# DLRM interaction tower on one core: a ninth one-hot field, sample pairs of the Gram product side by side in the array, four Gram banks, and a reordered end

## The chip, the cores and the metric

The kernel runs on one NeuronCore of a Trainium2 chip, in float32. The metric is the device time of one execution in microseconds (us). TensorE (PE) multiplies and transposes, its weight loads are shown as an engine of their own (PEld); VectorE is DVE, ScalarE is ACT, GpSimd is POOL, and SyncE (SP) issues the plain DMAs.

## The reference, cut to what matters

```python
# B = 2048 samples, 26 embedding tables of 1000 to 125000 rows x 128, float32
e = stack([tbl_f[ids[:, f]] for f in range(26)], axis=1)           # (B, 26, 128)
combined = concatenate([e, r_dense_x[:, None, :]], axis=1)         # (B, 27, 128)
interact = einsum('bfd,bgd->bfg', combined, combined)              # a 27 x 27 Gram matrix per sample
z = interact[:, TRIU_I, TRIU_J]                                    # its 351 pairs above the diagonal
h = concatenate([z, r_dense_x], axis=1)                            # (B, 479)
h = maximum(h @ W_top1 + b_top1, 0)                                # 512
h = maximum(h @ W_top2 + b_top2, 0)                                # 256
y = h @ W_top3                                                     # (B, 1)
```

## The kernel before, in words

The 2048 samples are 16 tiles of 128 (`TILES`), four tiles to a batch (`BT`, `NB` = 4 batches of `SB` = 512 samples). The embeddings of a tile reach PE in two ways.

**Gathered fields.** 18 of the 26 tables (`GATHERED`) are read by POOL: `gather(t)` (L345) issues one indirect DMA for each field, 128 rows of 512 bytes, into one of `GS` = 2 buffers `gat`. `gather(t)` starts when all transposes of tile t-2 are done (`transposed`, L352). PE turns each field with `transpose_fill` (L385), four fields to a "fill" (`TF` = 5 fills a tile, the last one of 2 fields), and ACT copies each fill into `ct` (`copy_fill`, L562).

**One-hot fields.** The 8 tables of 1000 rows in `ONEHOT` lie in SBUF, each split into a high and a low float32r part (`tab_hi`, `tab_lo`). For each batch and field DVE compares the ids with row numbers and writes 8 one-hot blocks (`build_chunk`, L661, into `ring`), PE multiplies each block by the high and the low part (`onehot_products`, L395, into the bank `prod`), ACT copies the 512 columns out (`copy_products`, L538), and `place_columns` (L548) spreads a tile's share into `ct`. Products of batch b+1 are made during the tiles of batch b: two fields in each tile. For batch 0 the eighth one-hot field is gathered instead, a nineteenth gather in each of the tiles 0 to 3 (L362 to L367).

**Gram product.** `ct` holds four samples side by side, 4 x 32 columns. `gram_chunk` (L436) does 8 such quads to a chunk and `GC` = 4 chunks to a tile: one float32 matmul to a quad, whose stationary operand is all 128 columns and whose moving operand is 4 x 27 columns; a float32 matmul stands in the trace as two weight loads and two matmuls. Only the four 27 x 27 blocks on the diagonal are used. A chunk fills two PSUM banks, and there are two such pairs (`gram`, L201), so chunk n waits until ACT and DVE have copied chunk n-2 (L446 to L448). ACT copies the blocks of samples 0 and 1 of the quads, DVE those of 2 and 3 (both `copy_gram`, L570 and L677), into `z1`.

**Pairs and layers.** `pick_pairs` (L686, DVE) transposes `z1` into `z2`, wraps it round and copies the 351 pairs into `zc`; `turn_pairs` (L473, PE, step "Z") turns them into `zt` by way of the bank `back`; `layer_step` (L494, step "L") does the three layers in blocks of 128 units, for a whole batch as one job, for the last batch as three jobs (tiles 12 and 13, tile 14, tile 15 which is the "tail").

**Order.** PE and ACT walk the same hand-written list of steps, `tile_steps(t)` (L79): T fills, O one-hot products, G Gram chunks, P placing, Z turned pairs, L layer blocks. DVE has its own loop (L719 to L736). In the last tile of a batch (u = 3) the list is T0 T1, a layer block, T2 T3, Z, O6, T4, a layer block, O7, G0, P, G1 to G3 (L119). In the last tile of all (L102) the four first-layer blocks of tile 14 (`E[0:4]`) stand behind the Gram chunks, and its second and third layers (`END`, L128) behind the last Z.

Of the kernel before, what the change touches and what calls it, by code (L numbers as in the profile page):

```python
# [7 lines left out]
P = 128  # L8
B = 2048
D = 128  # L10
NF = 27
DENSE = 26
# [8 lines left out]
ONEHOT = [1, 5, 8, 12, 13, 14, 21, 24]  # L21
# [14 lines left out]
NS = 3  # L36
ND = 1 + NO - NS

COLUMN_OF = GATHERED + ONEHOT[NO - 1:] + ONEHOT[NO - NS:NO - 1] + [DENSE] + ONEHOT[:NO - NS]
# [39 lines left out]
def tile_steps(t):  # L79
# [16 lines left out]
    if t == 0:  # L96
        A = [("O", 0, m) for m in range(NO - 1)]
        S = [("S", m) for m in range(NO - 1)]
# [20 lines left out]
    return T[0:2] + J[5:6] + T[2:4] + Z + O[6:7] + T[4:5] + J[6:7] + O[7:8] + G[0:1] + PL + G[1:4]  # L119
# [8 lines left out]
END = [("Z", TILES - 1), ("L", NB, 2, 0), ("L", NB, 2, 1), ("L", NB, 3, 0)]  # L128
# [26 lines left out]
def order_of(b, m):  # L155

    return NO * b + m - (b > 0)


NP = NO * NB - 1  # L160


def build(nc, dense_t, ids, ids_t, w1, b1, w2, b2, w3, out, tables):
    with ExitStack() as ctx:
# [11 lines left out]
        idx = sb("idx", [P, TILES, 26], I32)  # L176
# [9 lines left out]
        z1 = sb("z1", [P, GROUPS, NF])  # L186
        z2 = sb("z2", [P, NF, PITCH])
        zc = sb("zc", [P, NPAIR])
# [15 lines left out]
        tail_banks += [gram[:, i, 4 * k:4 * k + 4, :].rearrange("p g s -> p (g s)") for i in range(2) for k in range(2)]  # L204
# [43 lines left out]
        def extra(t, c):  # L248

            return 1 if t < BT and c == TF - 1 else 0  # L250

        def extra_rows(t):
            return oh_last[:, 0, t * D:(t + 1) * D]
# [5 lines left out]
        def raw_table(m):  # L259
# [5 lines left out]
            if m < 7:  # L265
                return h1[0:OH_P, 2 * (m - 5):2 * (m - 4), :].rearrange("p m s -> p (m s)")
# [3 lines left out]
        id_rows = idb[0:NO, 0, :, :].rearrange("p r c -> p (r c)")[:, 0:SB]  # L270
        id_rows_f = tab_lo[0:NO, NO - 1, 0:BT, :].rearrange("p k s -> p (k s)")
        pick_row = tab_hi[0:NO, NO - 1, :, :]
        ids_homes = [h2[:, 0, :], h2[:, 1, :], zt[:, 2, :]]

        def spread_ids(m):
            return gram[:, m % 4 // 2, 4 * (m % 2):4 * (m % 2) + 4, :].rearrange("p g s -> p (g s)")

        def products_home(b, m):

            return oh[:, b % 2, 1 + m, :] if m < NO - NS else oh_last[:, (m + 1 - (NO - NS)) % NS, :]  # L280

# [5 lines left out]
        def _(sp):  # L287
            def load_idb(n):
                b, m = divmod(n + 1, NO)
                if n >= NO - 1 + IDB:  # L290
                    sp.wait_ge(built, OH_K * (n - IDB + 1))
# [484 lines left out]
```

## Time and profile before

| what | us |
|---|---|
| median of 3 runs (645.85 to 651.26) | 646.13 |
| the profiled execution | 639.27 |
| its span, first to last instruction | 637.5 |
| PE busy in it | 426.5 |
| POOL busy in it | 285.2 |
| DVE busy in it | 256.6 |
| ACT busy in it | 208.0 |
| mean granted TensorE clock, share of 2.4 GHz | 0.813 |

Busy times overlap, and none comes near the span; so the table alone names no engine that bounds the kernel. The profile has to be read stretch by stretch: who is busy and who waits while POOL issues the gathers of a tile, and while it does not.

### The profile page before, as it was taken

The page shows a single profiled execution, that of the slowest core. Times are in us where ns is not written, and L with a number is a line of the kernel's source. Part 1 is how long each engine was busy: PE and PEld are TensorE (multiplying, and loading weights), DVE is VectorE, ACT ScalarE, POOL GpSimd, SP SyncE. Part 2 cuts the span into 40 slices and gives each one's busy share as a digit, 9 for nine tenths or more (in the row PEclk, how much of TensorE's full clock was granted, in tenths as well). Part 3 has the DMA queues.
Part 4 walks back from the last instruction along what each step waited for, and adds up shares of the span by engine and source line. Part 5 has one row for each costly group of instructions (what it writes and reads, how often), then busy time and mean ns, then how long its engine had stood idle before and what let it go on. Part 6 is the DMA issues. An engine that isn't in the chain of part 4 may idle for free. (4 is left out here: it accounts for less than half of the span.)

```text
span 637.5 us, 5979 instructions
## 1 busy us (share of the span) xinstructions
PE 426.5 (67%) x2219; PEld 334.6 (52%) x2219; DVE 256.6 (40%) x451; ACT 208.0 (33%) x355; POOL 285.2 (45%) x300
## 2 busy tenths in 40 slices
PE   6996167085557949549393791965939478685988
PEld 4765156064445635438263570654726445463987
DVE  7993253172615318146161631714716020302132
ACT  4542033051423315224052431323305232333553
POOL 7877715527172460724617154073452727073000
PEclk9999569577685969869687795897969769695899
DMA  8923112122121211203112121031110202011000
GB/s 225 268 63 98 54 25 55 45 45 55 26 70 30 49 50 34 71 21 63 45 28 68 30 54 38 17 81 28 46 45 14 54 22 54 8 47 29 1 1 1
DMA packets 23204, 32.77 MB, mean 51 GB/s; under 512 B 6643, under 2 KB 16502, under 8 KB 23176
## 3 DMA queue, kind: packets, MB, share of 16 engines
q0 software_dynamic: 9344, 19.16, 11.4%
q1 hardware_dynamic: 13832, 13.24, 8.7%
q8 instruction: 18, 0.29, 0.2%
q14 instruction: 10, 0.08, 0.0%
HBM read 32.36 MB, written 0.01 MB: 51 GB/s over the span
## 5 line engine op out<-in xcount | busy, mean ns | idle before, releaser
L357 POOL DMA_INDIRECT gat<-in_tbl,idx x288 | 279.1, 969 | 293.8 <-PE front L390 161.7
L443 PE MATMUL gram<-ct 128*128 128x108 f32 x1024 | 146.1, 299 | 139.4 <-issue 75.5
L443 PEld LDWEIGHTS gram<-ct 128*128 128x128 f32 x1024 | 138.6, 213 | 148.6 <-issue 80.1
L682 DVE COPY z<-gram 32x216 f32<-32x216 f32 x128 | 49.2, 384 | 327.1 <-remote 204.2
L674 DVE TENSOR_SCALAR ring<-idb,rowid 125x516 fp32r<-125x516 int32 x192 | 132.4, 745 | 36.5 <-remote 20.0
L575 ACT COPY z<-gram 32x216 f32<-32x216 f32 x128 | 42.0, 328 | 226.8 <-remote 167.0
L416 PE MATMUL prod<-ring,tab_hi 125*128 125x512 f32 x240 | 100.9, 420 | 3.5 <-issue 1.2
L418 PE MATMUL prod<-ring,tab_lo 125*128 125x512 f32 x240 | 97.3, 405 | 0.0
L390 PE MATMUL front<-ident,gat 128*128 128x128 f32 x288 | 58.3, 328 | 52.6 <-ACT ct L567 31.3
L390 PEld LDWEIGHTS front<-ident,gat 128*128 128x128 f32 x288 | 43.6, 171 | 71.7 <-issue 69.0
L567 ACT COPY ct<-front 128x512 f32<-128x512 f32 (+2 forms) x80 | 74.7, 992 | 2.5 <-PE front L390 1.8
L416 PEld LDWEIGHTS prod<-ring,tab_hi 125*128 125x128 f32 x240 | 47.3, 197 | 17.2 <-issue 3.3
L418 PEld LDWEIGHTS prod<-ring,tab_lo 125*128 125x128 f32 x240 | 47.2, 197 | 9.7
L546 ACT COPY oh<-prod 128x512 f32<-128x512 f32 x20 | 11.7, 585 | 74.8 <-PE prod L418 41.6
L480 PE MATMUL back<-zt,w1z 117*128 117x512 f32 (+2 forms) x84 | 33.9, 541 | 0.0
L691 DVE STREAM_TRANSPOSE z<-z 128x864 f32<-128x864 f32 x16 | 30.3, 1896 | 0.8
L556 ACT COPY ct<-oh 128x768 f32<-128x768 f32 x16 | 25.0, 1564 | 0.4
L480 PEld LDWEIGHTS back<-zt,w1z 117*128 117x128 f32 x84 | 16.4, 204 | 16.3 <-issue 15.7
L484 PE MATMUL back<-h,w2s 128*128 128x512 f32 (+2 forms) x56 | 24.2, 580 | 0.6 <-ACT zt L585 0.6
L546 ACT COPY oh_last<-prod 128x512 f32<-128x512 f32 x11 | 6.4, 585 | 51.6 <-remote 28.1
L668 DVE TENSOR_SCALAR ring<-h,rowid 125x512 fp32r<-125x512 f32 x40 | 17.6, 506 | 2.3 <-issue 2.3
L595 ACT ACTIVATE h<-back,b1s 128x512 f32<-128x512 f32 (+2 forms) x14 | 8.6, 611 | 26.8 <-PE back L480 23.9
(70 smaller groups left out, 206.3 us busy)
## 6 DMA issues: line engine op xcount, KB each, us to landing
idb<-in_ids_t SPq DMA_DIRECT2D x24, 258.0 KB
gat<-in_tbl,idx POOLq DMA_INDIRECT x288
oh<-in_tbl SPq DMA_DIRECT2D x3, 448.0 KB
oh<-in_dense_t SPq DMA_DIRECT2D x4, 256.0 KB
gat<-in_tbl SPq DMA_DIRECT2D x2, 448.0 KB
h<-in_tbl SPq DMA_DIRECT2D x2, 448.0 KB
w1z<-in_w SPq DMA_DIRECT2D x1, 702.0 KB
w2s<-in_w SPq DMA_DIRECT2D x1, 512.0 KB
```

Source lines behind the costliest of these rows:

```text
L357: nc.gpsimd.indirect_dma_start(out=gat[:, t % GS, i, :], out_offset=None, in_=tables[f][:, :], in_offset=bass.IndirectOffsetOnAxis(ap=idx[ ...
L390: ins = nc.tensor.transpose(front[:, (TF * t + c) % 2, n, :], gat[:, t % GS, col, :], ident[:, :])
L416: nc.tensor.matmul(prod[:, :], tab_hi[0:OH_P, m, k, :], ring[0:OH_P, k, 0:SB], start=(k == 0), stop=False)
L418: nc.tensor.matmul(prod[:, :], tab_lo[0:OH_P, m, k, :], ring[0:OH_P, k, 0:SB], start=False, stop=(k == OH_K - 1)).then_inc(used, 1)
L443: ins = nc.tensor.matmul(gram[:, c % 2, i, 0:SPG * NF].rearrange("p (j f) -> p j f", j=SPG), four.rearrange("p j f -> p (j f)"), four[:, : ...
L480: ins = nc.tensor.matmul(dst, w1z[0:ZP, k, units], zt[0:ZP, k, lo:hi], start=False, stop=(k == ZK - 1))
L556: nc.scalar.copy(ct[:, t % 2, :, :, NG + NS:NF].rearrange("p g j e -> p e j g"), src)
L567: nc.scalar.copy(ct[:, t % 2, :, :, cols.start:cols.start + n].rearrange("p g j f -> p f j g"), src).then_inc(front_free, 1)
L575: ins = nc.scalar.copy(z1[QUAD * j:QUAD * (j + 1), c * CG:(c + 1) * CG, :], gram[QUAD * j:QUAD * (j + 1), c % 2, :, NF * j:NF * (j + 1)])
L674: nc.vector.tensor_scalar(ring[0:OH_P, k, :], idb[0:OH_P, n % IDB, :, 0:IW], rowid[0:OH_P, k:k + 1], None, ALU.is_equal).then_inc(built, 1)
L682: ins = nc.vector.tensor_copy(z1[QUAD * j:QUAD * (j + 1), c * CG:(c + 1) * CG, :], gram[QUAD * j:QUAD * (j + 1), c % 2, :, NF * j:NF * (j ...
L691: nc.vector.transpose(z2[:, :, 0:QUAD], z1[:, :, :].rearrange("p g f -> p f g")).then_inc(z1_turned, 1)
```

## The change

`ONEHOT` gets table 25 as a ninth field, so 17 tables are gathered in each tile; in batch 0 the last two one-hot fields (`NX` = 2) are gathered, 19 gathers in a tile as before. The third O step of a batch's last tile is new; O6 moves ahead of T3 and Z. The ids arrive with 19 columns to a tile instead of 26. The descriptor scratch of POOL's DMAs is set to 8192 bytes, `zc` shares the memory of `z1`, and `tab_hi` and `tab_lo` get a ninth table each. Each Gram matmul becomes two: samples 0 and 1 of a quad with 64 stationary and 2 x 27 moving columns into partitions 0 to 63, samples 2 and 3 into partitions 64 to 127 and the same columns; a chunk now fills one bank, and with four banks chunk n waits for the copies of chunk n-4. In the last tile `E[0:4]` stands before the last fill and `E[4:7]` behind the Gram chunks, and the tail's four matmuls with the dense part of `W_top1` are issued before the last Z.

```diff
-ONEHOT = [1, 5, 8, 12, 13, 14, 21, 24]
+ONEHOT = [1, 5, 8, 12, 13, 14, 21, 24, 25]
-NS = 3
+NS = 4
+NX = 2
+NA = NO - NX
...
     if t == TILES - 1:
-        return T[0:1] + N[4:5] + T[1:2] + N[5:6] + T[2:3] + Z + T[3:4] + N[6:7] + T[4:5] + G + E[0:4]
+        return T[0:1] + N[4:5] + T[1:2] + N[5:6] + T[2:3] + Z + T[3:4] + N[6:7] + E[0:4] + T[4:5] + G + E[4:7]
...
-    return T[0:2] + J[5:6] + T[2:4] + Z + O[6:7] + T[4:5] + J[6:7] + O[7:8] + G[0:1] + PL + G[1:4]
+    return T[0:2] + J[5:6] + T[2:3] + O[6:7] + T[3:4] + Z + T[4:5] + O[7:8] + J[6:7] + O[8:9] + G[0:1] + PL + G[1:4]
...
-END = [("Z", TILES - 1), ("L", NB, 2, 0), ("L", NB, 2, 1), ("L", NB, 3, 0)]
+END = [("Z", TILES - 1)]
...
-        z1 = sb("z1", [P, GROUPS, NF])
+        z1_flat = sb("z1", [P, GROUPS * NF])
+        z1 = z1_flat[:, :].rearrange("p (g f) -> p g f", f=NF)
+
+        zc = z1_flat[:, 0:NPAIR]
-        zc = sb("zc", [P, NPAIR])
...
-        gram = psum("gram", [P, 2, CG, P])
+        gram = psum("gram", [P, 4, SB])
...
+        def gram_bank(n):
+
+            return gram[:, n % 4, 0:CG * 2 * NF].rearrange("p (i f) -> p i f", f=2 * NF)
...
-                if t < BT:
-                    f = ONEHOT[NO - 1]
-                    nc.gpsimd.indirect_dma_start(
-                        out=extra_rows(t), out_offset=None, in_=tables[f][:, :],
+                if t < BT:
+                    for e, f in enumerate(ONEHOT[NA:]):
+                        nc.gpsimd.indirect_dma_start(
+                            out=extra_rows(t, e), out_offset=None, in_=tables[f][:, :],
...
-                if n >= 2:
-                    pe.wait_ge(gram_act, n - 1)
-                    pe.wait_ge(gram_dve, n - 1)
+                if n >= 4:
+                    pe.wait_ge(gram_act, n - 3)
+                    pe.wait_ge(gram_dve, n - 3)
                 for i in range(CG):
-                    four = ct[:, t % 2, c * CG + i, :, :]
-                    ins = nc.tensor.matmul(gram[:, c % 2, i, 0:SPG * NF].rearrange("p (j f) -> p j f", j=SPG),
-                                           four.rearrange("p j f -> p (j f)"), four[:, :, 0:NF], start=True, stop=True)
+                    for h in range(2):
+                        two = ct[:, t % 2, c * CG + i, 2 * h:2 * h + 2, :]
+                        ins = nc.tensor.matmul(gram_bank(n)[64 * h:64 * (h + 1), i, :].rearrange("p (j f) -> p j f", j=2),
+                                               two.rearrange("p j f -> p (j f)"), two[:, :, 0:NF], start=True, stop=True)
...
                 if n == 1:
-                    nc.tensor.matmul(dst, w1d[:, units], oh[:, b % 2, 0, lo:hi], start=True, stop=False)
+                    if columns != TAIL_JOB:
+                        dense_part(bank, columns, m)
...
+            for m in range(M1):
+                if m == 2:
+
+                    pe.wait_ge(gram_act, GC * (TILES - 1) + 2)
+                    pe.wait_ge(gram_dve, GC * (TILES - 1) + 2)
+                dense_part(tail_banks[m], TAIL_JOB, m)
             turn_pairs(TILES - 1)
-            layer_step(NB, 2, 0)
-            layer_step(NB, 2, 1)
...
-    nc = bacc.Bacc("TRN2", target_bir_lowering=False, num_devices=1)
+    nc = bacc.Bacc("TRN2", target_bir_lowering=False, num_devices=1, dynamic_dma_scratch_size=8192)
```

## Rows read from the trace of the kernel before

**Rows 1.** The page: span, busy time of the engines, and GB/s in 40 slices.
```profile
span 637.5 us, 5979 instructions
PE 426.5 (67%) x2219; PEld 334.6 (52%) x2219; DVE 256.6 (40%) x451; ACT 208.0 (33%) x355; POOL 285.2 (45%) x300
...
GB/s 225 268 63 98 54 25 55 45 45 55 26 70 30 49 50 34 71 21 63 45 28 68 30 54 38 17 81 28 46 45 14 54 22 54 8 47 29 1 1 1
```

**Rows 2.** Line 357, the gathers: what POOL waited for before them.
```profile
L357 POOL DMA_INDIRECT gat<-in_tbl,idx x288: 940/944/1785, 3.5 to 580.1; - x144
  PE front L390: 161.7, 10
  PE front L392: 46.7, 3
```

**Rows 3.** Timeline of POOL: start, duration, gather, idle before it.
```profile
213.37 0.95 POOL L357 DMA_INDIRECT gat<-in_tbl,idx  x1 [17.01 <-PE front L390]
215.92 0.95 POOL L357 DMA_INDIRECT gat<-in_tbl,idx  x1 [1.60 <-issue]
217.17 0.95 POOL L357 DMA_INDIRECT gat<-in_tbl,idx  x1 [0.31 <-issue]
...
293.26 0.94 POOL L357 DMA_INDIRECT gat<-in_tbl,idx  x1 [17.66 <-PE front L390]
```

**Rows 4.** Windows on the 13 stretches of gathers: each engine's busy time (instructions), clock.
```profile
174.20:196.30 22.10, 13.37 (x82) 12.03 (x81) 4.65 (x9) 4.40 (x8) 16.92 (x18) 0.79 0.25 64
253.40:275.50 22.10, 9.71 (x67) 8.70 (x67) 2.18 (x4) 4.20 (x7) 16.90 (x18) 0.77 0.28 75
sum 288.90, PE 166.23 PEld 138.04 DVE 52.49 ACT 58.71 POOL 219.88; mean PE 12.79 PEld 10.62 DVE 4.04 ACT 4.52 POOL 16.91
```

**Rows 5.** Windows on three parts of tile 5's cycle: PE, PEld, DVE, ACT, POOL.
```profile
253.40:263.50 10.10, 9.71 (x67) 8.70 (x67) 2.18 (x4) 4.19 (x7) 7.65 (x9) 1.00 0.36 99
263.50:278.20 14.70, 0.01 (x1) 0.00 (x0) 0.00 (x0) 0.01 (x1) 9.35 (x10) 0.57 0.19 49
278.20:293.30 15.10, 13.27 (x61) 10.15 (x61) 13.14 (x23) 7.80 (x14) 0.04 (x1) 0.86 0.10 18
```

**Rows 6.** Timeline of tile 6's gathers: PE, PEld and DVE while they run.
```profile
306.81 0.29 PEld L443 LDWEIGHTS gram<-ct 128*128 128x128 f32 x1 [0.54 <-issue]
306.83 0.75 DVE L674 TENSOR_SCALAR ring<-idb,rowid 125x516 fp32r<-125x516 int32 x1 [1.38 <-issue]
...
307.50 0.34 PE L443 MATMUL gram<-ct 128*128 128x108 f32 x1 [1.06 <-issue]
...
308.24 0.29 PEld L443 LDWEIGHTS gram<-ct 128*128 128x128 f32 x1 [1.14 <-issue]
308.93 0.34 PE L443 MATMUL gram<-ct 128*128 128x108 f32 x1 [1.09 <-issue]
```

**Rows 7.** Timeline of PE: the fourth Gram chunk of tiles 3, 5 and 12.
```profile
192.16 3.72 PE L443 MATMUL gram<-ct 128*128 128x108 f32 x16 [8.67 <-issue]
...
279.21 3.61 PE L443 MATMUL gram<-ct 128*128 128x108 f32 x16 [15.70 <-DVE z L682]
...
547.16 3.72 PE L443 MATMUL gram<-ct 128*128 128x108 f32 x16 [6.37 <-DVE z L682]
```

**Rows 8.** Timeline behind the last gather: Gram chunks of tiles 14 and 15.
```profile
595.50 3.72 PE L443 MATMUL gram<-ct 128*128 128x108 f32 x32
...
602.54 3.72 PE L443 MATMUL gram<-ct 128*128 128x108 f32 x32
...
614.45 7.22 PEld L443 LDWEIGHTS gram<-ct 128*128 128x128 f32 x64 [1.24 <-ACT ct L567]
614.45 7.39 PE L443 MATMUL gram<-ct 128*128 128x108 f32 x64 [1.00 <-ACT ct L567]
```

**Rows 9.** Timeline: the third layer, over four 32-row outputs (330), over one (635).
```profile
330.51 0.62 PE L489 MATMUL back<-h,w3s 128*1 128x128 f32 x16
...
635.12 0.60 PE L489 MATMUL front<-h,w3s 128*1 128x128 f32 x4 [0.46 <-ACT h L595]
```

**Rows 10.** Groups by line and shape: count, busy us, mean ns, idle before.
```profile
L674 DVE TENSOR_SCALAR ring<-idb,rowid 125x516 fp32r<-125x516 int32 x192 | 132.4, 745 | 36.5 <-remote 20.0 <-PE prod L418 10.5 <-issue 4.8
L416 PE MATMUL prod<-ring,tab_hi 125*128 125x512 f32 x240 | 100.9, 420 | 3.5 <-issue 1.2 <-DVE ring L674 1.1 <-ACT oh_last L546 0.7
L418 PE MATMUL prod<-ring,tab_lo 125*128 125x512 f32 x240 | 97.3, 405 | 0.0
```

**Rows 11.** Timeline behind the last Gram chunk: pairs, turned pairs, tile 14's second layer.
```profile
621.88 0.78 DVE L682 COPY z<-gram 32x216 f32<-32x216 f32 x2 [1.00 <-PE gram L443]
...
625.37 0.59 PE L470 MATMUL back<-ident,zc 128*117 128x128 f32 x3
...
626.52 1.16 PE L484 MATMUL back<-h,w2s 128*128 128x128 f32 x8 [0.57 <-ACT zt L585]
```

More of the change, by code:

```diff
@@ L96, in tile_steps @@
     if t == 0:
-        A = [("O", 0, m) for m in range(NO - 1)]
-        S = [("S", m) for m in range(NO - 1)]
+        A = [("O", 0, m) for m in range(NA)]
+        S = [("S", m) for m in range(NA)]
         return (S[0:4] + A[0:1] + S[4:5] + A[1:2] + S[5:6] + T[0:1] + A[2:3] + S[6:7] + T[1:2] + A[3:4] + T[2:3]
@@ L155, in order_of @@
 def order_of(b, m):
-    return NO * b + m - (b > 0)
-NP = NO * NB - 1
+    return NO * b + m - NX * (b > 0)
+NP = NO * NB - NX
 def build(nc, dense_t, ids, ids_t, w1, b1, w2, b2, w3, out, tables):
@@ L200, in build @@
         prod = psum("prod", [P, SB])
-        gram = psum("gram", [P, 2, CG, P])
+        gram = psum("gram", [P, 4, SB])
         back = psum("back", [P, SB])
         tail_banks = [front[:, i, :, :].rearrange("p f s -> p (f s)") for i in range(2)]
-        tail_banks += [gram[:, i, 4 * k:4 * k + 4, :].rearrange("p g s -> p (g s)") for i in range(2) for k in range(2)]
+        tail_banks += [gram[:, i, :] for i in range(4)]
         tail_banks += [front[:, 0, 1:TCH, :].rearrange("p f s -> p (f s)")]
@@ L248, in extra, with extra_rows @@
         def extra(t, c):
-            return 1 if t < BT and c == TF - 1 else 0
-        def extra_rows(t):
-            return oh_last[:, 0, t * D:(t + 1) * D]
+            return NX if t < BT and c == TF - 1 else 0
+        def extra_rows(t, e):
+            return oh_last[:, e, t * D:(t + 1) * D]
         def gathers_landed(t, c):
@@ L311, in _ @@
                 if m == 1:
-                    sp.dma_start(idx[:, 1:TILES, :], ids[:, 26:].rearrange("p (t f) -> p t f", f=26)
+                    sp.dma_start(idx[:, 1:TILES, :], ids[:, NG + NX:].rearrange("p (t f) -> p t f", f=NG + NX)
                                  ).then_inc(ids_rest_in, 16)
             sp.wait_ge(rows_ready, 2)
-            for n in range(NO - 1, NO - 1 + IDB):
+            for n in range(NA, NA + IDB):
                 load_idb(n)
@@ L390, in transpose_fill @@
                     ins = nc.tensor.transpose(front[:, (TF * t + c) % 2, n, :], gat[:, t % GS, col, :], ident[:, :])
-                if extra(t, c):
-                    ins = nc.tensor.transpose(front[:, (TF * t + c) % 2, len(cols), :], extra_rows(t), ident[:, :])
+                for e in range(extra(t, c)):
+                    ins = nc.tensor.transpose(front[:, (TF * t + c) % 2, len(cols) + e, :], extra_rows(t, e), ident[:, :])
                 ins.then_inc(transposed, 1)
@@ L408, in onehot_products @@
                     return
-                if b == 0 or (b, m) == (1, NO - 1):
+                if b == 0 or (b == 1 and m >= NA):
                     pe.wait_ge(hi_ready, m + 1)
@@ L471, in turn_pairs, with dense_part @@
                 ins.then_inc(back_done, 1)
+            def dense_part(bank, columns, m):
+                b, lo, hi = columns
+                nc.tensor.matmul(bank[:, 0:hi - lo], w1d[:, m * P:(m + 1) * P], oh[:, b % 2, 0, lo:hi], start=True, stop=False)
             def layer_block(bank, columns, n, m):
@@ L629, in _ @@
                     elif kind == "O":
-                        if q[0] == 0 and q[1] + 2 < NO - 1:
+                        if q[0] == 0 and q[1] + 2 < NA:
                             split_high(q[1] + 2)
                         copy_products(*q)
-                        if q[0] == 0 and q[1] + 3 < NO - 1:
+                        if q[0] == 0 and q[1] + 3 < NA:
                             copy_spread(q[1] + 3)
-                        if tuple(q) == (0, NO - 2):
-                            split_high(NO - 1)
+                        if tuple(q) == (0, NA - 1):
+                            for m in range(NA, NO):
+                                split_high(m)
                     elif kind == "P":
@@ L714, in _ @@
             split_low(0)
-            for m in range(1, NO - 1):
+            for m in range(1, NA):
                 split_low(m)
@@ L727, in _ @@
                 if t == 0:
-                    split_low(NO - 1)
+                    for m in range(NA, NO):
+                        split_low(m)
                 for field in fields[1:]:
```

59 lines of the change are left out of this document (27 added, 32 removed).

## The prediction

> **What bounds the kernel now.** I read the page first. PE is busy 426.5 us of a span of 637.5, POOL 285.2, DVE 256.6 and ACT 208.0 [rows 1]: no engine fills the span, so the time lies in how they wait for each other. Second, the view of line 357 asks what POOL waits for: 161.7 + 46.7 = 208.4 us in 13 waits, each for PE's transposes of the tile whose buffer it wants next [rows 2]. A gather follows the one before it after 0.944 us of work and 0.30 of gap, 1.25 us [rows 2, 3], so 18 of them take 22 us, and then POOL stands still for some 15 to 18 us (17.01 and 17.66 in the two rows shown) until it may start again.
>
> Third, the windows show what the others do in the meantime. Over the 13 stretches of gathers, 288.9 us, PE is busy 166.2 and DVE only 52.5 [rows 4]. In tile 5 the reader sees the cycle: for 10.1 us PE works almost without a break (9.71 busy); then, with the last 10 gathers still to run, come 14.7 us in which PE, DVE and ACT do nothing; then 15.1 us without gathers, PE busy 13.3 and DVE 13.1 [rows 5]. The timeline of tile 6 shows such a standstill from inside: a Gram matmul or weight load starts only every 0.7 us (307.50, 308.24, 308.93), in the same beat as a one-hot build on DVE before which the profile shows no wait either (306.81 and 306.83) [rows 6]. Behind the last gather the same instructions run 128 to 7.39 us, one in 0.058 [rows 8]. What slows the engines there I can't name from the trace; it begins in a run of Gram instructions beside gathers and ends with them (tile 5's last gather ends at 275.5, the others go on at 278.2). So a tile's cycle is the gathers' time plus the work left over at their end, in series. PE's rate counts only in that remainder and behind the last gather.
>
> **Fewer gathers.** Tiles 4 to 15 have 17 instead of 18, tiles 0 to 3 have 19 before and after. 12 x 1.25 = -15.0 us, all on the path by the reading above. If PE's remainder grew to take the place, it would be 0.
>
> **The Gram product.** Before, a tile has 64 pairs of load and matmul in 7.39 us, 0.1155 a pair, with PEld busy 7.22 of it [rows 8]. After, it has 128 pairs, each half as wide in both loads and columns. The row nearest to them is the third layer: 16 matmuls of 128 columns take 0.62 us when they go to four row ranges of the output, where 4 take 0.60 when they go to one [rows 9]. Narrow outputs thus run side by side, at 0.62/16 = 0.039 a pair. 128 x 0.039 = 5.0 us a tile. The bounds: 3.7 if the two halves overlap wholly and each costs half of 0.1155; 7.4 if they come one after the other; 14.8 if a pair keeps its price of 0.1155 whatever its width. I take 5.0, since its row is the only one with outputs side by side.
>
> It is worth that in two places. Tiles 14 and 15 run their chunks behind the last gather: 2 x (5.0 - 7.4) = -4.8 (from -7.4 to +14.8). In eight tiles, of which rows 7 show the first, one between and the last, the fourth chunk comes only after or late in the standstill, because it waits for copies of the second one ("DVE z L682"), and takes 3.7 us at the lower clock: twice the 1.86 that 16 matmuls take behind the last gather [rows 7, 8]. With four banks it waits for no copy of its own tile. If it gets ahead of the standstill, 3.7 go; if it stays, a chunk costs 5.0/4 x 2 = 2.5, and 1.2 go. The middle, 2.45 x 8 = -19.6 (from -29.6 to +29.6, the latter by the price of 14.8 a tile). What is then late next in these eight is DVE: the copies of the chunks and `pick_pairs`, which stand in the remainder either way.
>
> A rule of the Trainium skill speaks against this term. In rows 8 loads and matmuls of the same 128 rows overlap: 7.22 and 7.39 us busy within 7.39. The page "TensorE: Matmul & The Clock Gate" (section "Part 3: Packing small matmuls — row/col tiling") says that a weight load overlaps matmuls in flight only when its row group differs; all halves here share their rows, so by it nothing would be gained, and the sum would be the second rival's. The trace disagrees with it for full-width loads.
>
> **The ninth field.** In each of three batches' last tiles it adds 8 builds of 0.745 = 6.0 us on DVE, 16 matmuls on PE (the 240 of line 416 cover 100.9 us for 30 fields, 3.4 a field, those of line 418 run between them; with the last one's 0.4 it is 3.8) and one copy on ACT [rows 10]. It stands behind T4, so beside gathers: tile 3's stretch has 13.37 us of PE and 4.65 of DVE in 22.1 [rows 4], and that hides it. Behind it in PE's queue stand the Gram chunks, which then begin up to 6.0 later and may fall out of the stretch: 0 to +6.0 each; I take +2, together +6. O6 moves ahead of T3 and Z: the same work before T4, and the builds of O7 start earlier; 0.
>
> **The rest.** The ninth table is 0.51 MB more in a start that moves 268 GB/s [rows 1]: 1.9 us of transfer beside the first fields; 0 to +2, taken +1. Half the descriptor scratch: once in 292 gathers the gap is 1.60 instead of 0.30 [rows 3]; should that be the end of the scratch, it comes some three times more, 3 x 1.3 = +3.9; 0 to +4, taken +2. `zc` in `z1`'s memory adds no wait: the next tile's first Gram chunk stands behind Z in PE's queue anyway. The last fill is one field shorter and the placing one field longer; both are small beside the 22 us of gathers; 0. The end: from the last copy of Gram blocks to the turned pairs is 3.5 us (621.88 to 625.37), and tile 14's second layer begins at 626.52, ahead of the tail's [rows 11]. Before, four first-layer blocks covered the wait; after, three second- and third-layer blocks and four dense parts do. The four blocks go in front of the last fill, where PE had a gap of 1.00 us [rows 8]. The work is the same; -1 (from -3 to +2).
>
> **Sum.** -15.0 - 4.8 - 19.6 + 6 + 1 + 2 - 1 = -31.4. Against the profiled execution's 639.3 us that is 607.9. The median of the runs, 646.1, lies 6.9 above the profiled execution; I take the loss over, so 615. The terms' ends give 591 to 657 for this case (all gains, -55; or the gathers alone with all costs and no gain from the Gram, +11).
>
> **Rivals.**
> First: the Gram overlaps wholly, and in every tile what it saves comes off the remainder, since PE is then ahead by it when the standstill comes. -15 - 16 x 3.7 = -74: 572. For it: the chunks stand in PE's queue ahead of everything that ends the cycle. Against it: in the standstill a lead of PE can be eaten up.
>
> Second: the halves run one after the other; Gram 7.4 a tile, and the fourth chunk gains nothing. -15 + 6 + 1 + 2 - 1 = -7: 639, at the edge of no change. For it: the third layer's stationary operand has one column, so rows 9 show nothing of two wide loads side by side.
>
> Third, slower: the price is one of instructions, not of columns. A tile's Gram has 256 instead of 128 of them, and the standstill shows that instructions beside gathers have a pace of their own, 0.7 us, whatever they do [rows 6]. The Gram then fills the stretch earlier and leaves more behind. It decides from 0.061 us a pair on, where (128 x 0.061 - 7.4) x 16 uses up the 7 us that the second rival gains. At 0.087, midway between 0.058 and 0.1155, a tile costs 3.7 more: two tiles pay it whole, and fourteen half, as the rest falls into the standstill: 7.4 + 25.9 - 7 = +26, so 672. For it: the beat of rows 6 is common to PE and DVE. Against it: 16 pairs in 0.62 us. The Trainium skill's page "NOTIFIC — the notification-queue block" (section 7.1) says that the block's internal pipeline pushes back on its producers rather than lose a record, and can so throttle an engine; no row here shows what the beat is, and with that rule this rival would be the likelier one.
>
> **How the numbers follow.** The forecast 0.48, the first rival 0.17, the second 0.15, the third 0.20. A measurement of this kernel tells about 1% from no change. Faster by over 1%: 0.45 of the first case, all of the first rival, half of the second: 0.70. Within 1%: 0.10. Slower: the third, 0.20. The range of 575 to 665 holds the forecast, the second rival, most of the first and the mild end of the third.
>
> **What would show it.** The gathers: stretches of 20.9 instead of 22.1 us for the gathers of tiles 4 to 15. The Gram: 128 pairs in about 5.0 us in tile 15; over 7.8 makes the third rival right. The four banks: no fourth chunk waiting for line 682's copies. The ninth field: a tile 3 whose remainder is not longer than tile 5's. The forecast is wrong if the standstills grow by what the gathers lose, or begin so early that the chunks stand behind them.

## The result, and the profile after

The changed kernel takes 658.2 us (median of 10 runs), the kernel before 646.3 beside it: a ratio of 1.017, 95% interval 1.013 to 1.021. (Ratios here leave out runs over 1.5% above their kernel's fastest, so they are not quite those of the medians.) Measured once more, with other kernels, it was 1.021 (1.014 to 1.029). The prediction was 615 us, faster by 5%; the change is slower by some 2%. The time lies inside the predicted range, but the direction was wrong, and the third rival, which had 0.20, was the nearest.

First the page of the profile after: its span and its busy times.

```profile
span 655.3 us, 8127 instructions
PE 416.8 (64%) x3279; PEld 302.6 (46%) x3279; DVE 273.7 (42%) x476; ACT 210.8 (32%) x359; POOL 275.8 (42%) x288
```

PE has less to do than before (416.8 us instead of 426.5 [rows 1], although there are three more field products), and yet the span is 17.8 us longer. POOL has 9.4 us less, near the 11.3 of the 12 gathers that are gone. Which of PE's instructions lost the time is seen in the groups by line. The Gram after (line 453):

```profile
L453 PE MATMUL gram<-ct 128*64 128x54 f32 x2048 | 129.5, 258 | 184.1 <-issue 179.1 <-ACT ct L585 4.4
```

And the same group of the kernel before (line 443):

```profile
L443 PE MATMUL gram<-ct 128*128 128x108 f32 x1024 | 146.1, 299 | 139.4 <-issue 75.5 <-DVE z L682 47.4 <-ACT z L575 11.5
```

Busy time fell by 16.6 us; the idle time in front of the Gram's matmuls rose by 44.7. Its kind changed too. The waits for DVE's copies, 47.4 us, are gone, as four banks should have it. "Issue", time in which PE waited for nothing that the profile shows, went from 75.5 to 179.1. That word is the mark of the standstill, as in [rows 6].

The cycle that [rows 5] showed before, with the Gram of tile 5, in three windows of the profile after: to the standstill, the standstill, the rest up to the next gather (columns as in rows 4). The gathers in this cycle are those of tile 7.

```profile
272.70:281.30 8.60, 6.44 (x69) 5.07 (x70) 0.00 (x0) 1.13 (x3) 6.57 (x7) 0.98 0.47 107
281.30:296.20 14.90, 3.69 (x17) 2.19 (x18) 2.18 (x4) 3.03 (x4) 9.44 (x10) 0.50 0.18 48
296.20:311.40 15.20, 13.80 (x107) 10.62 (x107) 12.93 (x23) 7.62 (x14) 0.00 (x0) 0.83 0.08 18
```

The gathers do take 20.9 us instead of 22.1, but the standstill comes after 8.6 us (7 gathers) instead of 10, with most of the Gram still to run. The granted clock in the standstill is 0.50, and what comes first behind it is still at that level: 63 narrow matmuls in 3.68 us, 0.058 each (clock 0.50 from 296.8 to 300.4 us). Before, 16 wide ones were left there, which took 3.61 [rows 7]. So this cycle shows where the Gram went, but it does not show the loss: its three windows add up to 38.7 us, those of [rows 5] to 39.9. Eight of the twelve cycles are longer than before, by 1.3 to 3.2 us, and four, this one among them, are shorter.

Behind the last gather, where nothing hinders, the timeline shows the halves as they should be:

```profile
637.95 3.81 PEld L453 LDWEIGHTS gram<-ct 128*64 128x64 f32 x128 [0.85 <-ACT ct L585]
637.95 3.94 PE L453 MATMUL gram<-ct 128*64 128x54 f32 x128 [0.61 <-ACT ct L585]
```

128 pairs in 3.94 us, against 64 wide ones in 7.39 [rows 8].

The span splits at two gathers, the first for tile 3 and the first for tile 15. Start: 112.1 us instead of 100.2, +11.9. Twelve cycles between them: 469.8 instead of 458.7, +11.1. End: 73.4 instead of 78.6, -5.2. Together +17.8.

### The profile page after: what moved, and what is told of

The parts are those of the page before. It is cut to its first block and busy times, and to the rows that moved or that the text cites. A ratio compares the mean times of both kernels' runs of the same rounds, so it can differ in the third digit from the quotient of the medians.

```text
span 655.3 us, 8127 instructions
## 1 busy us (share of the span) xinstructions
PE 416.8 (64%) x3279; PEld 302.6 (46%) x3279; DVE 273.7 (42%) x476; ACT 210.8 (32%) x359; POOL 275.8 (42%) x288
## 5 line engine op out<-in xcount | busy, mean ns | idle before, releaser
L366 POOL DMA_INDIRECT gat<-in_tbl,idx x272 | 266.1, 978 | 323.8 <-PE front L399 166.3
L453 PE MATMUL gram<-ct 128*64 128x54 f32 x2048 | 129.5, 258 | 184.1 <-issue 179.1
L453 PEld LDWEIGHTS gram<-ct 128*64 128x64 f32 x2048 | 105.5, 170 | 214.4 <-issue 205.9
L689 DVE TENSOR_SCALAR ring<-idb,rowid 125x516 fp32r<-125x516 int32 x216 | 148.5, 744 | 20.4 <-remote 11.6
L425 PE MATMUL prod<-ring,tab_hi 125*128 125x512 f32 x264 | 113.2, 429 | 22.9 <-ACT oh_last L564 18.5
L427 PE MATMUL prod<-ring,tab_lo 125*128 125x512 f32 x264 | 108.2, 410 | 1.3 <-issue 1.3
L425 PEld LDWEIGHTS prod<-ring,tab_hi 125*128 125x128 f32 x264 | 52.5, 199 | 44.9 <-issue 27.7
L427 PEld LDWEIGHTS prod<-ring,tab_lo 125*128 125x128 f32 x264 | 52.5, 199 | 11.2 <-issue 1.0
L399 PE MATMUL front<-ident,gat 128*128 128x128 f32 x272 | 46.2, 302 | 10.3 <-DMA gat<-in_tbl,idx 7.3
L399 PEld LDWEIGHTS front<-ident,gat 128*128 128x128 f32 x272 | 35.2, 155 | 20.6 <-issue 10.1
```

The source lines that it names most:

```text
L366: nc.gpsimd.indirect_dma_start(out=gat[:, t % GS, i, :], out_offset=None, in_=tables[GATHERED[i]][:, :], in_offset=bass.IndirectOffsetOnAx ...
L399: ins = nc.tensor.transpose(front[:, (TF * t + c) % 2, n, :], gat[:, t % GS, col, :], ident[:, :])
L425: nc.tensor.matmul(prod[:, :], tab_hi[0:OH_P, m, k, :], ring[0:OH_P, k, 0:SB], start=(k == 0), stop=False)
L427: nc.tensor.matmul(prod[:, :], tab_lo[0:OH_P, m, k, :], ring[0:OH_P, k, 0:SB], start=False, stop=(k == OH_K - 1)).then_inc(used, 1)
L453: ins = nc.tensor.matmul(gram_bank(n)[64 * h:64 * (h + 1), i, :].rearrange("p (j f) -> p j f", j=2), two.rearrange("p j f -> p (j f)"), tw ...
L689: nc.vector.tensor_scalar(ring[0:OH_P, k, :], idb[0:OH_P, n % IDB, :, 0:IW], rowid[0:OH_P, k:k + 1], None, ALU.is_equal).then_inc(built, 1)
```

## The experiments

Each edit is to the kernel named; a ratio is to the kernel before on the same chip, with its 95% interval. Where the runs of a kernel scattered too much for one, medians stand instead. "Held" means that a tile's gathers wait for the Gram of the tile two before it. The expectations sometimes say "pairs" or "matmuls" of the Gram for what are instructions, loads counted in: a tile has 64 wide or 128 narrow pairs, 128 or 256 instructions.

**The change taken apart.** Each profile is one execution, so a difference of two profiles has the scatter of both. Theory N, from the third rival: the halves lose because twice the instructions stand beside the gathers. First, the kernel before with only the small scratch:

```diff
-    nc = bacc.Bacc("TRN2", target_bir_lowering=False, num_devices=1)
+    nc = bacc.Bacc("TRN2", target_bir_lowering=False, num_devices=1, dynamic_dma_scratch_size=8192)
```

> The kernel before with nothing but the scratch of 8 KB. Theory S (the start lost its 11.9 us, counted to tile 3's first gather, because the gathers of tile 0 are held up while the tables load: the 13th starts at 25.8 us instead of 21.6): the same delay shows here, tile 3's first gather moves from 100.2 to 105 or later, and the whole time grows by 4 to 12 us (ratio 1.006 to 1.019). Rival F (the delay is the ninth table's, which loads beside those gathers): tile 3's first gather stays within 2 us of 100.2 and the ratio is 0.997 to 1.005.

1.003 (0.997 to 1.009): the scratch costs nothing that can be measured, up to 5 us at most. Yet tile 3's first gather came at 109.6 us in its profile. Both theories miss a part: the start is late as in theory S, but the time is not longer. As this kernel has no ninth table, the table is not needed for a late start; e2, next, has a late one (111.4 us) with the large scratch (see the start, below).

Second, the kernel before with only the halves and the four banks:

```diff
-        gram = psum("gram", [P, 2, CG, P])
+        gram = psum("gram", [P, 4, SB])
...
-                if n >= 2:
-                    pe.wait_ge(gram_act, n - 1)
+                if n >= 4:
+                    pe.wait_ge(gram_act, n - 3)
...
+                    for h in range(2):
+                        two = ct[:, t % 2, c * CG + i, 2 * h:2 * h + 2, :]
+                        ins = nc.tensor.matmul(gram_bank(n)[64 * h:64 * (h + 1), i, :]...
```

> The kernel before with nothing but the Gram as two halves of 64 over four banks: 18 gathers, eight one-hot fields, the large scratch. Theory N (what the halves lose is one of instructions: 256 instead of 128 a tile beside the gathers, so that 50 to 95 pairs stay behind the standstill instead of 16): the cycles of tiles 3 to 15 grow by 1 to 2 us each and the whole time by 8 to 20 us (ratio 1.012 to 1.03), although the last tile's Gram falls from 7.4 to 4 us. Rival C (columns decide, and the halves gain as they do in the unhindered tail: 3.7 us a tile): 20 to 50 us faster (ratio 0.92 to 0.97), and the time that the changed kernel lost is from the ninth field.

1.044 (1.026 to 1.063), over the upper end of theory N's range; rival C is out. The twelve cycles took 481.2 us instead of 458.7.

Third, the changed kernel with the Gram undone (the last diff reversed):

> The changed kernel with the Gram undone: 128 wide, two buffers of two banks; the ninth field, the scratch of 8 KB and the new end stay. Theory N: the cycles get the 15 us of twelve missing gathers, less the ninth field's matmuls; against the kernel before the time is -15 of gathers, +6 of the field, +4 to +12 at the start, 0 to -1 at the end: 0.985 to 1.01. Rival C: it is slower than the changed kernel, ratio 1.03 or more.

1.009 (1.002 to 1.015): 0.9% faster than the changed kernel's 1.017, and rival C, which wanted 1.03 or more, is out again. Its twelve cycles took 447.2 us. So in the profiles the halves cost the cycles +22.5 us in the kernel before (481.2 - 458.7) and +22.6 in the changed one (469.8 - 447.2). The times agree for the kernel before, 1.044 being some 28 us (16 to 40). For the changed kernel they give less: from 1.009 to 1.017, or to the repeat's 1.021, is 6 to 8 us, so the size there is not settled; the profiled execution of e3 took 635.8 us, the median of its runs 640.7.

Fourth, to tell the number of instructions from what the halves bring besides (theory Q, which is N made general: so many instructions get through beside a stretch of gathers, whatever they are), the halves of e2 with the second of each two left out (half of the products are not computed):

```diff
-                    for h in range(2):
+                    for h in range(1):
```

> e2_halves with the second half of each Gram pair left out: 128 narrow matmuls a tile instead of 256, so half of the products are not computed. Theory Q (instructions count): the cycles come back to those of the kernel before or a little less, as 128 are left again: ratio 0.95 to 1.00. Rival (what the halves lost is from four banks, two copies' order or the PSUM layout, not from the count): it stays near e2_halves, 1.03 to 1.05.

0.990 (0.985 to 0.996), as theory Q has it: four banks and narrow outputs as in e2, but the old number of instructions, and the loss is gone. It also halves the Gram's work, but it was not by work that e2 lost: its Gram keeps PE busy for 133.8 us, that of the kernel before for 146.1.

What does the onset of the standstill go by? Here is the window from the first gather of the cycle with tile 5's Gram to the onset, in the kernel before:

```profile
253.40:262.80 9.40, 9.01 (x63) 8.17 (x63) 2.18 (x4) 3.49 (x7) 7.25 (x8) 1.00 0.38 106
```

The same window of e2:

```profile
277.30:285.80 8.50, 6.18 (x70) 4.99 (x70) 0.00 (x0) 1.26 (x3) 6.60 (x7) 1.00 0.39 109
```

Of e3, with its standstill and the rest of its cycle in two more windows:

```profile
260.80:270.10 9.30, 9.10 (x62) 8.26 (x63) 2.17 (x4) 3.37 (x7) 7.15 (x8) 1.00 0.46 105
270.10:281.40 11.30, 0.72 (x7) 0.55 (x5) 0.79 (x4) 1.57 (x4) 8.56 (x10) 0.71 0.22 54
281.40:296.40 15.00, 13.25 (x60) 10.06 (x60) 12.12 (x21) 6.97 (x12) 0.38 (x2) 0.88 0.10 23
```

And of e8:

```profile
254.20:261.40 7.20, 7.01 (x66) 5.90 (x67) 0.14 (x1) 1.41 (x4) 5.64 (x6) 1.00 0.40 121
```

The reader is to add the counts in brackets over the five engines, in the first row of each: 145, 150, 144 and 144; in the changed kernel, above, 149. The time to the onset goes from 7.2 to 9.4 us, the gathers from 6 to 8, but the instructions are nearly the same. A tile's Gram alone has 128 of them at full width and 256 in halves: the first nearly fits into 145, the second does not. By this reading a Gram in less PE time lost.

But this is one cycle of each kernel, and where its window ends is a choice: with the first row of [rows 5], 0.7 us longer, the kernel before has 154, and in the changed kernel the Gram's dense run is over at 278.4 us, 5.7 us after the gather. Other cycles have other numbers. Two of the changed kernel:

```profile
153.90:162.40 8.50, 6.63 (x90) 5.49 (x92) 1.02 (x3) 2.95 (x5) 6.60 (x7) 1.00 0.34 79
542.40:550.90 8.50, 8.47 (x57) 4.24 (x57) 0.00 (x0) 1.52 (x3) 6.61 (x7) 1.00 0.17 46
```

And one of the kernel before:

```profile
138.80:150.90 12.10, 11.39 (x83) 10.46 (x84) 5.92 (x11) 4.13 (x8) 9.36 (x10) 1.00 0.29 72
```

These are 197, 124 and 196 instructions, the first two in the same 8.5 us and beside the same 7 gathers. (The second follows a dense stretch: 257 instructions in the 10 us ahead of it, 77 ahead of the first.) So 145 is no fixed allowance, and in the changed kernel the gathers issued so far would fit the onset as well as the count. What the runs show is the price: more instructions for the same products lose beside gathers (e2), and fewer of the same kind do not (e8).

e3's standstill, its second row, is also 3.6 us shorter than the changed kernel's (11.3 against 14.9). In the changed kernel PE goes on some 4 us after the last gather's start (here at 296.86 us, after 292.64); in five of the twelve cycles of the kernel before it goes on ahead of that start, as with the chunk at 192.16 [rows 7]. In this cycle that is the larger part of what the halves cost (e3's three rows add up to 35.6 us, the changed kernel's to 38.7). Why it can end sooner there was not tried by itself.

**Keeping the Gram away from the gathers.** In four kernels POOL waits for the Gram instead of the transposes:

```diff
-                    pool.wait_ge(transposed, TF * (t - GS + 1))
+                    pool.wait_ge(gram_done, GC * (t - GS + 1))
```

> The kernel before, but the gathers of a tile wait for the last Gram chunk of the tile two before it instead of for its last transposes, so that no Gram stands beside them. Theory G (the standstill needs a dense stream of Gram instructions beside the gathers): no standstill in tiles 4 to 15, 128 pairs in 7.4 us ahead of the gathers, and beside the 22 us of gathers go the transposes and the one-hot products; a cycle of 27 to 33 us instead of 38, 60 to 130 us faster (ratio 0.80 to 0.91). Rival A (any work beside the gathers comes to a standstill after some 8 us, whatever it is): the Gram's 7.4 us are added to each cycle, 60 to 90 us slower (ratio 1.09 to 1.14).

0.908 (0.893 to 0.924): at the edge of theory G's range, rival A is out. But theory G's picture was wrong. In the cycle with tile 5's Gram there is a standstill with no Gram in it:

```profile
247.70:255.50 7.80, 7.80 (x34) 5.10 (x33) 5.21 (x10) 4.84 (x6) 5.95 (x7) 1.00 0.25 55
255.50:270.00 14.50, 1.10 (x6) 0.65 (x4) 5.78 (x8) 1.17 (x2) 11.04 (x12) 0.70 0.31 77
```

It comes after 90 instructions, so those just ahead of the gathers seem to count as well. The gain is 9% because a standstill now holds up transposes and field products, and PE has fewer instructions behind it. Then the same hold in the changed kernel, in e2 and in e3:

> The changed kernel with its gathers held as in e4_hold_before. Theory Q (a stretch of gathers lets some 140 to 200 instructions through, whatever they are and however fast they come, and then one per 0.7 us; only what stands beside gathers counts): the halves now run apart from the gathers, as in the tail, at 4 to 7 us a tile instead of 8 to 16; with 15 us fewer gathers that is 30 to 55 us under e4_hold_before, ratio 0.82 to 0.87 to the kernel before. Rival Q2 (the instructions just ahead of the gathers count too, as the standstills of e4_hold_before that begin after 83 to 126 instructions hint): 256 halves ahead of each stretch leave nothing of the allowance, the standstills begin within 6 us of the first gather, ratio 0.89 to 0.97, no better than e4_hold_before.

> The kernel before with the halves over four banks, gathers held. Theory Q: 0.84 to 0.89, under e4_hold_before (0.908) by what the halves give where no gather stands beside them. Rival Q2: 0.91 to 0.98, over e4_hold_before.

> The changed kernel with the full-width Gram (e3_full_width), gathers held. Theory Q: slower than e5_hold_after by 20 to 40 us: 0.88 to 0.91. Rival Q2: faster than e5_hold_after, 0.88 to 0.91, and by the 15 us of missing gathers under e4_hold_before.

0.894 (0.886 to 0.902), 0.892 (0.886 to 0.899), and for e7 589.3 us beside 634.3. The halves do pay here, as theory Q has it: e5 is 22 us under e7, and e6 is under e4, where rival Q2 wanted it the other way. But e5 and e7 lie some 2% above theory Q's ranges and e6 at the end of its own; e5 lies inside Q2's range too. So something of Q2 is true, as in e4's early standstills. The ninth field brought nothing (e5 beside e6).

**Giving the allowance back.** If some 145 instructions belong to one stretch of gathers, a pause should restore them. First by a second wait, ahead of the 9th gather of each tile, on the fourth chunk's transposes of the tile before (`transposed >= TF * (t - 1) + 4`), in e5 and e6:

> e5_hold_after with each tile's gathers in two bursts: the first 8 as there, the other 9 held until the fourth chunk of the tile before has been transposed. Theory Q (the allowance of 140 to 200 instructions belongs to a stretch of gathers, and a pause restores it): bursts of 10 to 11 us end before the allowance does, no standstill over 3 us, cycles of 27 to 31 us instead of 33.5, ratio 0.80 to 0.87. Rival B (a pause restores nothing, or the second burst only comes to stand beside the Gram): the standstills move to the second burst and the gathers end later, ratio 0.90 to 0.96.

> The same two bursts (8 and 10 gathers) on e6_halves_hold, which has eight one-hot fields. Theory Q: 0.80 to 0.87. Rival B: 0.90 to 0.96.

0.879 (0.868 to 0.890) and 0.888 (0.881 to 0.895): between the two. The wait was mostly over before the 8th gather, so there was rarely a pause. In e11's three cycles that had one of some 2 us (from 204.5, 267.4 and 328.6 us) no standstill of over 1 us came, and they took 29 to 30 us instead of 33; but one without a pause, from 297.8 us, had none either and took 30.7. With them ran the changed kernel again:

> The changed kernel as it is, once more, on the chip that runs the two others. Its ratio to the kernel before should repeat 1.013 to 1.021 of the first measurement; a start whose standstill begins at 55 us instead of 26 (as in the profile of the kernel before) would show that the 11.9 us of the start are chance and no part of the change: then 1.000 to 1.015.

1.021 (1.014 to 1.029); the slowdown repeats. Then the pause forced in every cycle by small POOL work, in e5 and in the changed kernel without the hold:

```diff
                 for c in range(TF):
+                    if t >= GS and c == 2:
+                        for n in range(8 * (t - GS), 8 * (t - GS + 1)):
+                            if n > 0:
+                                pool.wait_ge(rested, n)
+                            nc.gpsimd.memset(rest[:, :], 0.0).then_inc(rested, 1)
```

> e5_hold_after with eight small memsets on POOL (some 3 us together) between the 8th and the 9th gather of every tile from the third on: each stretch of gathers is cut in two. Theory Q (a pause of 2 us or more restores the allowance of 140 to 200 instructions): standstills under 4 us a cycle, cycles of 29 to 31 us instead of 33.4 although the gathers end 3 us later, 30 to 45 us faster than e5_hold_after: ratio 0.81 to 0.86. Rival (the pause restores nothing): cycles longer by the 3 us, 0.91 to 0.97.

> The changed kernel, its gathers where they were beside the Gram, with the same pause and nothing else. Theory Q: two allowances a cycle instead of one, so that the whole Gram and most of the transposes come through: standstills shrink from 14.7 to under 8 us a cycle, cycles from 39 to 32 to 36 us, ratio to the kernel before 0.86 to 0.97. Rival: the gathers end 3 us later and the standstill with them, ratio 1.05 to 1.09.

0.828 (0.816 to 0.841), and 575.8 us beside 635.7 for the changed kernel with nothing but the pause, where it was 1.02 without: theory Q's numbers in both. In e14's timeline POOL clears a buffer that nobody reads, and the gathers end 3 us later:

```profile
292.79 0.95 POOL L373 DMA_INDIRECT gat<-in_tbl,idx  x1 [0.30 <-issue]
293.73 3.23 POOL L371 MEMSET rest<- 128x304 f32 x8
297.12 0.95 POOL L373 DMA_INDIRECT gat<-in_tbl,idx  x1 [0.16 <-issue]
```

The last kernels ask what the change itself is worth under the pause: the Gram undone in e14, a pause half as long, the pause alone in the kernel before, and eight fields held and paused beside a repeat of e16.

> e14_pause with the Gram undone to full width. Theory: where no standstill takes them, halves save 3.5 us in each of 12 to 14 tiles; the full width is 35 to 55 us slower than e14_pause's 0.828: ratio 0.885 to 0.915. Rival (even there the instructions count, the halves fill an allowance that the wide pairs do not): 0.80 to 0.84.

> e14_pause with four memsets instead of eight (1.6 us instead of 3.2). If a pause this short still restores the allowance, cycles get 1 to 1.5 us shorter: ratio 0.80 to 0.83. If the gathers under way at its start (a gather lands some 2 us after its issue) leave no gap, the standstills come back: 0.86 to 0.90.

> The kernel before with nothing but the pause between the 8th and the 9th gather of a tile (16 smaller memsets, some 3 us): two added lines in the gather's loop. Theory Q: the standstills of some 10 to 16 us a cycle shrink to under 6: ratio 0.88 to 0.95; the whole change, measured with the pause in both (e15_pause_unheld at 575.8 us), then gains by the halves what it lost without it, and e18 comes out 5 to 30 us slower than e15. Rival: no faster than e15 by less than the standstills leave, 0.86 to 0.90, so that the change loses with the pause too.

> The kernel before with the gathers held behind the Gram and the pause between the 8th and the 9th (eight fields, full-width Gram, large scratch). By the prediction's terms the ninth field is worth -15 + 6 = -9 us, so this comes out 6 to 14 us slower than e16_full_pause: ratio 0.815 to 0.83. If PE's and DVE's work bounds the cycle now, and not the gathers, the ninth field only adds its matmuls: 0.79 to 0.80.

> e16_full_pause as it was, once more beside e19: 0.798 to 0.813 again.

e16: 0.805 (0.798 to 0.813); repeated as e20, 530.3 us beside 634.6 (515.0 to 532.1), which is 0.836 and misses the range of a repeat. e17: 530.7 us beside 633.8, between its two ranges. e18: 0.844 (0.838 to 0.851), under both of its ranges. e19: 0.825 (0.816 to 0.834). So e16 is not slower than e14, where its theory wanted 35 to 55 us: the rival holds. And e18, the kernel before with nothing but the pause, is some 40 us under e15: the change loses with the pause too, against the theory. Windows of one cycle (Gram and gathers of the same tiles) show why. e14: first burst, pause, second burst to the onset, rest.

```profile
284.00:292.80 8.80, 6.63 (x32) 4.31 (x31) 8.66 (x15) 4.67 (x7) 6.64 (x8) 1.00 0.33 75
292.80:297.10 4.30, 4.30 (x15) 2.35 (x14) 3.42 (x6) 2.04 (x3) 3.76 (x9) 1.00 0.13 34
297.10:305.70 8.60, 7.64 (x68) 4.96 (x66) 0.00 (x0) 1.28 (x2) 6.64 (x7) 1.00 0.32 76
305.70:314.10 8.40, 5.44 (x93) 4.82 (x93) 4.01 (x8) 4.07 (x7) 1.94 (x3) 0.80 0.10 25
```

e16, the second burst whole:

```profile
283.40:292.10 8.70, 8.00 (x35) 5.37 (x34) 8.63 (x15) 4.96 (x6) 6.59 (x7) 1.00 0.34 77
292.10:296.50 4.40, 4.40 (x20) 3.22 (x19) 1.20 (x2) 0.97 (x2) 3.82 (x10) 1.00 0.42 75
296.50:307.10 10.60, 9.33 (x58) 7.04 (x56) 2.18 (x4) 4.37 (x6) 8.16 (x9) 1.00 0.20 55
307.10:314.60 7.50, 4.46 (x21) 4.49 (x22) 4.38 (x9) 1.98 (x6) 0.33 (x1) 0.66 0.04 9
```

The first bursts have 93 and 97 instructions and no standstill. In the second the next Gram arrives: e14's halves use up 143 instructions in 8.6 us and stop; e16's full width has spent 133 when the burst ends after 10.6. The Gram's group by line says the same for the whole run, e14 and e16:

```profile
L460 PE MATMUL gram<-ct 128*64 128x54 f32 x2048 | 111.7, 264 | 81.0 <-issue 71.1 <-ACT ct L592 9.4
```
```profile
L455 PE MATMUL gram<-ct 128*128 128x108 f32 x1024 | 137.5, 298 | 38.7 <-DVE z L699 24.3 <-ACT ct L587 9.9 <-issue 4.5
```

26 us less busy, 42 us more idle: the halves' gain is eaten by "issue" (71.1 against 4.5) even here. The fastest versions are e14, e16, e17 and e19, at 0.80 to 0.84; which of them is first these runs don't settle.

**The start.** The 11.9 us come from a standstill in the one-hot phase, before the first cycle. Windows of two stretches in it, the kernel before:

```profile
28.00:44.00 16.00, 14.12 (x63) 10.48 (x62) 14.84 (x28) 7.12 (x10) 12.65 (x12) 1.00 0.42 108
44.00:60.00 16.00, 12.79 (x76) 11.11 (x75) 8.18 (x13) 5.67 (x8) 12.34 (x13) 1.00 0.40 100
```

and e4, whose instructions are the same up to the gathers of tile 2:

```profile
28.00:44.00 16.00, 10.63 (x43) 8.26 (x43) 10.69 (x20) 4.94 (x7) 12.65 (x12) 0.89 0.41 108
44.00:60.00 16.00, 6.99 (x23) 5.38 (x24) 7.40 (x10) 4.54 (x6) 12.28 (x13) 0.79 0.18 49
```

The same program part ran without a standstill in one profile and with one in the other. Of the unheld kernels' profiles, e8 had the early start of the kernel before (100.6 us to tile 3's gathers), and e1, e2, e3 and the changed kernel a late one (107.8 to 112.1). e15, the changed kernel with the pause, had an early one, at 100.3 us. And e16 and e20 are one and the same kernel; here is tile 3's first gather in each:

```profile
100.51 0.94 POOL L369 DMA_INDIRECT gat<-in_tbl,idx  x1 [2.91 <-remote]
```
```profile
111.50 0.94 POOL L369 DMA_INDIRECT gat<-in_tbl,idx  x1 [3.07 <-remote]
```

These 11 us are the whole difference of their profiles (518.6 and 528.6 us), for the twelve cycles took 354.4 and 353.4. So the 11.9 us belong to the execution that was profiled, as far as these runs show, and not to the change; how often each start comes in either kernel is not known. In the times the change costs 11.2 us (1.0174 of 646.3), in the two profiles 17.8.

## Why the prediction was wrong

*The reading.* "A tile's cycle is the gathers' time plus the work left over at their end, in series" held in the main (in five cycles of the kernel before PE went on ahead of the last gather), and the standstill was seen. "PE's rate counts only in that remainder" was the mistake behind the failed step. The halves need less of PE's time and lost; what counts is how many instructions PE needs.

*The failed step: the eight tiles' fourth chunk, -19.6 us.* Measured, the halves cost the twelve cycles +22.5 (e2) and +22.6 (the changed kernel against e3). The chunk no longer waits for copies, as predicted, but it does not get ahead of the standstill: a tile has 256 instructions, the standstill came after 149 in tile 5's cycle, and 63 of 128 matmuls come out behind it. The prediction had named this as a sign of being wrong ("begin so early that the chunks stand behind them"). In the tail only the size was off: a tile's Gram was put at 5.0 us and measured 3.94, near the lower bound of 3.7. The third layer was the wrong neighbour, for the two sides overlap in full: 0.031 a pair, not 0.039. e8 shows it, where only the pairs of one side are left, at the same granted clock of 1.00: half as many take the same 3.94 us.

```profile
601.73 3.81 PEld L448 LDWEIGHTS gram<-ct 128*64 128x64 f32 x64 [1.25 <-ACT ct L572]
601.73 3.94 PE L448 MATMUL gram<-ct 128*64 128x54 f32 x64 [1.01 <-ACT ct L572]
```

The trace also disagrees with the rule that was cited against this term: the Trainium skill's page "TensorE: Matmul & The Clock Gate" ("Part 3: Packing small matmuls — row/col tiling") says a weight load overlaps matmuls in flight only when the row groups differ; in the changed kernel's tail 3.81 us of loads and 3.94 of matmuls, all of the same rows, lie within 3.94 us. (The same section also lets a load go ahead into the background weight buffer; that would agree.)

*Fewer gathers -15.0, ninth field +6.* Together -9; e3 measured -11.5 in the twelve cycles (447.2 against 458.7), and the changed kernel beside e2 -11.3 (469.9 against 481.2). The sum is right, the stretches of 20.9 us included, its parts less so. In the three cycles with the ninth field's products, e3 has +9.0 and the changed kernel beside e2 +2.1, where +6 and three gathers less make +2.25; in the other nine they have -20.5 and -13.4, where the forecast was -11.25. By the prediction's own sign (tile 3's remainder no longer than tile 5's) the field cost more than hoped: tile 3's cycle is 41.6 us long, tile 5's 38.8 (before 39.2 and 39.8). Where the standstill is shortened, e5 beside e6 shows no gain from it, and e16 and e20 lie on either side of e19.

*Scratch +2, ninth table +1.* e1 puts the scratch at +1.7 (-2 to +5). The table's cost was not measured by itself; the start's +11.9 is mostly scatter, as shown.

*The end: -4.8 for two tiles' Gram, -1 for the order.* -5.2 together, so the sum is near. The order brought nothing in e3, which has it with the wide Gram: 78.9 us against 78.6. So the Gram gave it all; e2, without the new order, has 74.9, with its last tile's Gram at a granted clock of 0.70 (5.49 us).

So in the profiles: -11.5 + 22.6 + 11.9 - 5.2 = +17.8, where the forecast had -9 - 19.6 + 3 - 5.8 = -31.4. Of the gap of 49 us, 42 are the Gram in the cycles. The times share it out otherwise: e3, all of the change but the Gram, costs 5.4 us (1.4 to 9.4) where its terms had -7, and the Gram costs 6 to 8 where the forecast had -24.4. So 30 us of a gap of 43 are the Gram by the times, and where the other 12 went is not shown.

*The third rival* named the cause, instructions beside the gathers, and that more is left behind the standstill: 63 matmuls instead of 16. It did not see that the standstill itself would end later than with the full width, and it had the price wrong. It raised the price of a pair (0.087 us, two tail tiles paying it whole), and a pair's price fell. Its +26 beside the measured +11 is therefore near by luck. What should have moved its chance: [rows 6] showed instructions of several engines paced alike whatever their size, and the first row of [rows 5], added over its brackets, is 154 instructions in 10.1 us. The prediction read busy shares there and did not add the counts. By the rule of "NOTIFIC — the notification-queue block" (section 7.1 of the Trainium skill) this rival would have been the likelier one; the runs agree with it in form, in that instructions are limited by number and not by work, but no run shows that it is notifications that hold them up.

*What stays open.* What holds the engines up. That they wait for instructions to be loaded, or for a full DMA engine, does not fit: in the changed kernel's standstill (281.3 to 296.2 us) the DMA view has one queue alone, that of the gathers (packets, MB, share of the 16 engines).

```profile
q0 software_dynamic: 352, 0.72, 18.1%
```

Whether the recording of instructions has a part in it is not shown: every execution here, the timed ones too, has a span of its instructions on record, so no run is without it. Why the engines were held up in one start and not in another: 28 to 60 us of the kernel before has over 300 instructions beside 25 gathers without a break, and the cycles themselves range from 124 to 197. And why some held cycles stop after 90. Four memsets instead of eight (e17) may or may not be enough.

## What to carry to other kernels

Where all engines slow to one beat beside a transfer that POOL issues, count the instructions up to that point, loads included, in a few kernels and in several cycles of each: if the count agrees better than the times, try saving instructions there, for an edit that makes more and smaller ones can lose even if it halves an engine's work behind the transfers. The cure that cost least here was to break the stretch of gathers: 3 us of pause in each tile gave the kernel before 16% (e18), and with the gathers held off the Gram 17 to 20%. And take an edit's price where the edit will run: the halves were faster by 3.45 us a tile behind the last gather and lost 22 us in all beside them in the profiles.

## What the runs showed of the hardware that was not expected

Two matmuls of 64 output partitions each, one to the upper and one to the lower half of the array's outputs, overlap fully together with their loads: 128 in 3.94 us, where 64 of one half alone took 3.94 as well (e8) and 64 of full width 7.39, all at a granted clock of 1.00.

Beside a run of indirect gathers, one per 1.25 us, PE, DVE, ACT and POOL together got 143 to 150 instructions through in 7.2 to 9.4 us, in one cycle each of six kernels (124 to 197 in others), and then little, in a beat of 0.7 us, mostly until the gathers were done. A pause of the gathers of 3.2 us gave such a number back (143 more in e14), so that gathers which end 3 us later made the changed kernel some 11% faster (575.8 us beside 635.7 is 0.906, where it was 1.02 without the pause). What does the counting is not known.
